# Holding back two tables and the weights, and gathering one more field in two pairs, in a 32-field embedding tower

## The chip, the cores and the metric

One core of a Trainium2 chip runs the whole kernel. The metric is the device time of one execution in microseconds, as the median of the runs. Engines are called PE (TensorE), DVE (VectorE), ACT (ScalarE), POOL (GpSimd) and SP (SyncE).

## What is computed

2048 samples, 32 fields. Each field has a table of 1000, 1250 or 12500 rows of 256 float32.

```python
e = jnp.stack([tbl_0[ids[:, 0]], ..., tbl_31[ids[:, 31]]], axis=1)     # 2048 x 32 x 256
dots = jnp.einsum('bnd,bmd->bnm', e, e)                                # pairs i < j: 496 per sample
h = jnp.concatenate([dots[:, iu, ju], dense_ctx], axis=1)              # 2048 x 512
h = jnp.maximum(h @ W_top1 + b_top1, 0.0)                              # 512
h = jnp.maximum(h @ W_top2 + b_top2, 0.0)                              # 256
y = h @ W_top3                                                         # 1
```

## The kernel before

The batch is 16 tiles of 128 samples, two tiles to a **pair**. For a tile the kernel needs the 32 embeddings of each sample with the 256 components on the partitions. There are two ways to that.

**Gathered fields.** POOL issues one indirect DMA for each field and tile (line 323), which brings 128 rows of 1 KB into one of 13 slots of `rows` (`RING`). PE turns them (line 337) in **quads** of four fields, each quad in two halves h = 0, 1 of 128 components; DVE copies half 0 and ACT half 1 from PSUM into `emb_t` (line 541). 26 fields are always gathered, so a tile has seven quads, numbered 0 to 6 in tile 0, 7 to 13 in tile 1, and so on; the seventh has two fields. Before POOL issues a gather into a slot that is in use, it waits for the semaphore `transposed[1]` of the quad that holds the slot (line 321). PE waits for `rows_loaded` of a quad before its first half (line 334).

**Selected fields.** The other six fields have tables of 1000 rows. SP loads each such table at the start (1000 KB, lines 275 and 276), ACT rounds it to `sel_high` (line 785, `high_table`), and DVE subtracts to get `sel_low` (line 618, `split_table`). A **job** then serves one field for a pair: DVE builds a one-hot matrix from the ids (line 635), PE multiplies it with the table in 32 matmuls (line 421, 16 for each half h), ACT and DVE copy the result into `emb_t` (line 549). Tables have places 0 to 5 in the order of loading (`table_place`); places 0 to 3 are the fields that pair 0 selects, places 4 and 5 the two fields that pair 0 gathers instead (`GATHERED[0] = 2`). In tiles 0 and 1 the seventh quad therefore has four fields.

From `emb_t` PE forms the dot products (line 361, four fills of 64 matmuls for a tile), DVE and ACT copy them out (line 556), DVE packs them, and three layers follow on PE (lines 383, 393, 401).

**Order.** Every engine has an order written out by hand. After tile 0's quads and the four jobs of pair 0 comes **period** t = 1 to 14 and then the last ones. Period t holds the dots and layers of tile t-1, the turning of tile t's quads (for even t also of tile t+1's first, for odd t > 1 without its first), and jobs for the next pair: two early jobs in an odd period, up to four late ones in an even one. The last late job stands around the turning of the seventh quad: half 0 before it, half 1 behind it, and then the next tile's first quad is turned. In period 1 the first early job stands right behind the first fill of dots, and it waits until its table has been split (line 413). DVE and ACT both wait for all weights and for `dense_ctx` before their first instruction of period 1 (lines 768, 769 and 893).

SP issues, in this order: ids, row numbers, for places 0 to 5 the ids of one job and then the table, both weight matrices, `dense_ctx`, and three small loads; later on the ids of each job and the stores of y.

Of the kernel before, what the change touches and what calls it, by code (L numbers as in the profile page):

```python
# [12 lines left out]
SPRAY = 16  # L13
TILED = 2
EARLY = 2
ROWS_AT_ONCE = 2
GATHERED = (2, 0, 0, 0, 0, 0, 0, 0)
SELECT_AFTER = (2, 3, 5, 6)


# [26 lines left out]
def build(nc, dense_ctx, ids, ids_by_field, table_row_numbers, tables, w1, b1, w2, b2, w3, y):  # L47
# [30 lines left out]
    def n_gathered(t):  # L78

        return n_rows + GATHERED[t // PAIR]  # L80

    rows_before = [sum(n_gathered(i) for i in range(t)) for t in range(tiles)]
    assert len(GATHERED) == tiles // PAIR and max(GATHERED) == GATHERED[0] <= quads * QUAD - n_rows

# [18 lines left out]
    def jobs(t):  # L103


        p = (t + 1) // PAIR
        if p >= tiles // PAIR:
            return []
        own = [(p, i) for i in range(GATHERED[p], n_sel)]
        return own if t == 0 else own[:EARLY] if t % PAIR else own[EARLY:]  # L110

    jobs_before = [sum(n_sel - GATHERED[q] for q in range(p)) for p in range(tiles // PAIR + 1)]

    def job_number(p, i):
        return jobs_before[p] + i - GATHERED[p]

# [9 lines left out]
    def table_place(i):  # L126

        return (i - GATHERED[0]) % n_sel

# [12 lines left out]
    with ExitStack() as ctx:  # L142
# [6 lines left out]
        def sem(name):  # L149
            return ctx.enter_context(nc.semaphore(name))  # L150
# [31 lines left out]
        def y_of(t):  # L182
            return hid2_of(t)[0:1, 0, :]
# [15 lines left out]
        def ids_of(p, i):  # L199

            return first_ids[:, i - GATHERED[0], :] if p == 0 else sel_ids[job_number(p, i) % 2][:]
# [34 lines left out]
        transposed = [sem(f"transposed{h}") for h in range(D_HALVES)]  # L236
# [22 lines left out]
        @block.sync  # L259
        def _(sp):  # L260
            def load_sel_ids(p, i):
                f = SELECTED[i]
                ids_of_pair = ids_by_field[f:f + 1, p * pair_cols:(p + 1) * pair_cols].to_broadcast([P, pair_cols])
                if p == 0:
                    sp.dma_start(ids_of(p, i), ids_of_pair).then_inc(first_ids_loaded[i - GATHERED[0]], DMA)
                else:
                    j = job_number(p, i)
                    if j >= jobs_before[1] + 2:
                        sp.wait_ge(onehot_built[1], j - 1)
                    sp.dma_start(ids_of(p, i), ids_of_pair).then_inc(sel_ids_loaded[j % 2], DMA)  # L270

            def load_table(n):
                table = tables[SELECTED[n]].rearrange("(c p r) w -> p c (r w)", p=select_rows, r=ROWS_AT_ONCE)
                raw = sel_raw[:, n, :].rearrange("p (c x) -> p c x", x=ROWS_AT_ONCE * width)
                sp.dma_start(raw[0:sprayed_rows], table[0:sprayed_rows]).then_inc(tables_loaded[n], DMA)
                sp.dma_start(raw[sprayed_rows:select_rows], table[sprayed_rows:select_rows]
                             ).then_inc(tables_loaded[n], DMA)

            sp.dma_start(ids_sb[:, 0, :], ids[0:P, :]).then_inc(ids_loaded[0], DMA)
            sp.dma_start(ids_sb[:, 1:tiles, :], ids[P:batch, :].rearrange("(t p) f -> p t f", p=P)  # L280
                         ).then_inc(ids_loaded[1], DMA)
            sp.dma_start(row_numbers[:], table_row_numbers).then_inc(numbers_loaded, DMA)
            first_jobs = jobs(0) + jobs(1)
            for n in sorted(range(n_sel), key=table_place):
                if table_place(n) < len(first_jobs):
                    load_sel_ids(*first_jobs[table_place(n)])
                load_table(n)
            sp.dma_start(w1_sb[:], w1.rearrange("(k p) n -> p k n", p=P)).then_inc(weights_loaded, DMA)
            sp.dma_start(w2_sb[:], w2.rearrange("(k p) n -> p k n", p=P)).then_inc(weights_loaded, DMA)
            sp.dma_start(ctx_sb[:], dense_ctx.rearrange("(t p) n -> p t n", p=P)).then_inc(ctx_loaded, DMA)  # L290
            with nc.allow_non_contiguous_dma(reason="columns of a few hundred words, once"):
                sp.dma_start(w3_sb[:], w3.rearrange("(k p) o -> p (k o)", p=P)).then_inc(weights_loaded, DMA)
                sp.dma_start(b1_sb[:], b1.rearrange("(k p) -> p k", p=P)).then_inc(weights_loaded, DMA)
                sp.dma_start(b2_sb[:], b2.rearrange("(k p) -> p k", p=P)).then_inc(weights_loaded, DMA)
            for job in first_jobs[n_sel:]:
                load_sel_ids(*job)
            for t in range(1, tiles + 1):
                sooner = 2 if t % PAIR else 1
                for job in jobs(t + 1)[:sooner]:
                    load_sel_ids(*job)  # L300
                sp.wait_ge(y_copied, t)
                sp.dma_start(y[(t - 1) * P:t * P, :].rearrange("s o -> o s"), y_of(t - 1)).then_inc(y_stored, DMA)
                for job in jobs(t + 1)[sooner:]:
                    load_sel_ids(*job)
            sp.wait_ge(y_stored, DMA * tiles)
# [23 lines left out]
        def _(pe):  # L329
# [97 lines left out]
            def odd_period(t):  # L427

                early = (jobs(t) + [None] * EARLY)[:EARLY]

# [177 lines left out]
        def _(dve):  # L608
# [44 lines left out]
            def odd_period(t):  # L653
                early = (jobs(t) + [None] * EARLY)[:EARLY]
                next_late = (jobs(t + 1) + [None])[0]

                def emb(at):
                    emb_copy(dve, 0, copy, quad_turned(t, at))

                dots_copy(dve, 0, copy, t - 1, 0)  # L660
                emb(0)
                build_onehot(early[1], 0)
                build_onehot(early[1], 1)
                emb(1)
                dots_copy(dve, 0, copy, t - 1, 1)
                emb(2)
                turn_dots(t - 1)
                turn_copy(dve, 0, copy, t - 1)
                emb(3)
                layer1_copy(dve, 0, bias_relu, t - 1)  # L670
                build_onehot(next_late, 0)
                emb(4)
                layer2_copy(dve, 0, bias_relu, t - 1)
                build_onehot(next_late, 1)
                emb(5)
                y_copy(t - 1)
                if t == 1:
                    emb(6)
# [97 lines left out]
        def _(act):  # L776
# [22 lines left out]
            def odd_period(t):  # L799
                early = (jobs(t) + [None] * EARLY)[:EARLY]  # L800

                def emb(at):
                    emb_copy(act, 1, copy, quad_turned(t, at))

                emb(0)
                dots_copy(act, 1, copy, t - 1, 0)
                emb(1)
                dots_copy(act, 1, copy, t - 1, 1)
                emb(2)
                if early[0]:  # L810
                    act.wait_ge(gram_done[0], t * fills_each)
                copy_selected(t, early[0])
                turn_dots(t - 1)
                turn_copy(act, 1, copy, t - 1)
                copy_selected(t, early[1])
                emb(3)
                layer1_copy(act, 1, bias_relu, t - 1)
                emb(4)
                layer2_copy(act, 1, bias_relu, t - 1)
                emb(5)  # L820
                if t == 1:
                    emb(6)
# [105 lines left out]
```

## Time and profile before

| what | value |
|---|---|
| median of 3 runs | 568.53 us (567.64 to 571.2) |
| the profiled execution, its own time | 572.52 us |
| its span, first to last instruction | 570.8 us |
| busy share PE, POOL, DVE, ACT | 91%, 72%, 66%, 47% |
| mean granted clock of TensorE | 0.985 |

The profiled execution lasted 1.72 us more than its span, and 3.99 us more than the median of the runs. Durations below come from it, and sums are made against its own time. A busy share counts only the time in which an engine executes; what POOL spends between two gathers is not in its share.

### The profile page before, as it was taken

Reading aid. Unit: us, or ns where it says so; the run is one execution under the profiler, and the core shown is the slowest. Engines: PE = TensorE matmul, PEld = TensorE weight load, DVE = VectorE, ACT = ScalarE, POOL = GpSimd, SP = SyncE. Lnnn points to the kernel's source line nnn. Section 1 sums busy time; section 2 is a strip of 40 time slices with the busy share of each in tenths; the row PEclk is TensorE's granted clock in tenths of the full one; section 3 lists DMA queues with packets and bytes.
Section 4 is the critical chain, followed back from the end, with each engine's and each line's share of the span. In section 5 each row is a group of like instructions: output and inputs, shape, how many; then the busy total and the mean of one; then the engine's idle time right before and its main releaser. Section 6 shows DMA issues by size and latency. Waiting matters only on the chain.

```text
span 570.8 us, 16707 instructions
## 1 busy us (share of the span) xinstructions
PE 522.1 (91%) x7304; PEld 500.1 (88%) x7304; DVE 376.8 (66%) x804; ACT 270.8 (47%) x405; POOL 408.6 (72%) x426
## 2 busy tenths in 40 slices
PE   0568998999999999999999999999999999899797
PEld 0468998999899998999899998999989998899786
DVE  1385976587675776767766866767766776656542
ACT  0444455345362554534654364645544445544641
POOL 6887777777777777777777777777777777767700
PEclk9998999999999999999999999999999999999798
DMA  8999434444334443444344434344443443443300
GB/s 185 259 248 263 112 107 121 111 130 123 115 110 120 128 116 114 118 122 123 113 113 117 133 115 119 104 126 125 115 120 113 120 124 103 116 106 99 107 11 1
DMA packets 36464, 70.30 MB, mean 123 GB/s; under 512 B 13024, under 2 KB 19440, under 8 KB 36392
## 3 DMA queue, kind: packets, MB, share of 16 engines
q0 software_dynamic: 20160, 55.08, 34.2%
q1 hardware_dynamic: 16232, 14.16, 10.3%
q8 instruction: 58, 0.95, 0.7%
q14 instruction: 14, 0.11, 0.1%
HBM read 69.20 MB, written 0.01 MB: 121 GB/s over the span
## 4 chain that ended last, share of the span: by engine, by line
PE 86%; POOL 5%; issue 3%; DMA 2%; ACT 2%; DVE 1%; DVEq 0%
PE sel_ps L421 30%; PE gram_ps L361 21%; PE tr_ps L337 15%; PE gram_ps L383 10%; POOL rows L323 5%; PE gram_ps L393 4%; DMA rows<-in_tbl,ids_sb 2%; PE gram_ps L401 1%; PE gram_ps L372 1%; PE tr_ps L383 1%; PE sel_ps L361 1%; PE tr_ps L361 1%; ACT emb_t L541 1%; DVE emb_t L541 0%; ACT dots L556 0%
## 5 line engine op out<-in xcount | busy, mean ns | idle before, releaser
L323 POOL DMA_INDIRECT rows<-in_tbl,ids_sb x420 | 407.9, 971 | 132.6 <-issue 123.4
L421 PE MATMUL sel_ps<-onehot,sel_high 125*128 125x256 f32 x736 | 189.1, 295 | 2.7 <-issue 2.3
L421 PE MATMUL sel_ps<-onehot,sel_low 125*128 125x256 f32 x736 | 182.2, 285 | 0.0
L541 ACT COPY emb_t<-tr_ps 128x512 f32<-128x512 f32 (+1 forms) x112 | 120.8, 1082 | 102.0 <-PE tr_ps L337 101.5
L421 PEld LDWEIGHTS sel_ps<-onehot,sel_high 125*128 125x128 f32 x736 | 142.6, 194 | 8.3 <-issue 5.7
L421 PEld LDWEIGHTS sel_ps<-onehot,sel_low 125*128 125x128 f32 x736 | 142.9, 194 | 0.0
L337 PE MATMUL tr_ps<-ident,rows 128*128 128x128 f32 x840 | 117.2, 282 | 26.8 <-DMA rows<-in_tbl,ids_sb 26.8
L541 DVE COPY emb_t<-tr_ps 128x512 f32<-128x512 f32 (+1 forms) x112 | 118.2, 1057 | 33.9 <-PE tr_ps L337 32.9
L361 PEld LDWEIGHTS gram_ps<-emb_t 128*64 128x64 f32 x3840 | 115.7, 138 | 15.4 <-issue 12.9
L361 PE MATMUL gram_ps<-emb_t 128*64 128x62 f32 x3840 | 120.5, 223 | 8.3 <-ACT emb_t L541 4.3
L635 DVE TENSOR_SCALAR onehot<-sel_ids,row_numbers 125x256 fp32r<-125x256 int32 x336 | 102.8, 373 | 34.4 <-PE sel_ps L421 34.4
L337 PEld LDWEIGHTS tr_ps<-ident,rows 128*128 128x128 f32 x840 | 97.2, 145 | 31.2 <-issue 17.2
L556 ACT COPY dots<-gram_ps 32x248 f32<-32x248 f32 x120 | 72.3, 602 | 68.6 <-PE gram_ps L361 64.8
L556 DVE COPY dots<-gram_ps 32x248 f32<-32x248 f32 x120 | 72.0, 600 | 37.9 <-PE gram_ps L361 33.8
L549 ACT COPY emb_t<-sel_ps 128x256 f32<-128x256 f32 x78 | 43.9, 650 | 45.7 <-PE sel_ps L421 45.7
L383 PE MATMUL gram_ps<-dots_t,w_sb 128*128 128x128 f32 x480 | 57.5, 279 | 0.0
L383 PEld LDWEIGHTS gram_ps<-dots_t,w_sb 128*128 128x128 f32 x480 | 56.3, 196 | 0.0
L393 PE MATMUL gram_ps<-dots_t,w_sb 128*128 128x128 f32 x240 | 29.4, 275 | 0.0
L393 PEld LDWEIGHTS gram_ps<-dots_t,w_sb 128*128 128x128 f32 x240 | 28.0, 192 | 0.1
L780 ACT ACTIVATE dots_t<-gram_ps,b_sb 128x128 f32<-128x128 f32 x30 | 9.4, 364 | 36.3 <-PE gram_ps L383 36.3
L642 DVE STREAM_TRANSPOSE dots_t<-dots 128x992 f32<-128x992 f32 x15 | 18.2, 1212 | 6.9 <-ACT dots L556 6.6
L618 DVE TENSOR_TENSOR sel_low<-sel_raw,sel_high 125x2048 fp32r<-125x2048 f32 x6 | 13.8, 2299 | 9.7 <-ACT sel_high L785 9.7
(48 smaller groups left out, 160.9 us busy)
## 6 DMA issues: line engine op xcount, KB each, us to landing
rows<-in_tbl,ids_sb POOLq DMA_INDIRECT x420
sel_raw<-in_tbl SPq DMA_DIRECT2D x6, 896.0 KB
sel_ids<-in_ids_by_field SPq DMA_DIRECT2D x42, 128.0 KB
w_sb<-in_W_top SPq DMA_DIRECT2D x1, 1024.0 KB
sel_raw<-in_tbl SPq DMA_DIRECT2D x6, 104.0 KB
dots_t<-in_ids_by_field SPq DMA_DIRECT2D x4, 128.0 KB, 12.7
w_sb<-in_W_top SPq DMA_DIRECT2D x1, 512.0 KB
ids_sb<-in_ids SPq DMA_DIRECT2D x1, 240.0 KB, 2.9
```

The lines of the kernel that those rows point to most:

```text
L323: pool.indirect_dma_start(out=rows[:, slot, :], out_offset=None, in_=tables[f], in_offset=bass.IndirectOffsetOnAxis(ap=ids_sb[:, t, f:f + ...
L337: last = nc.tensor.transpose(tr_ps[h][g % 2][:, j, :], rows[:, slot, h * P:(h + 1) * P], ident[:])
L361: last = nc.tensor.matmul(out[c * fields:(c + TILED) * fields, g, :], own.rearrange("p s f -> p (s f)"), own[:, :, 0:firsts], start=(h == ...
L383: last = nc.tensor.matmul(mlp_ps(t, k)[:, at:at + P], w1_sb[:, i, m * P:(m + 1) * P], feat_of(t)[:, i, :], start=(i == 0), stop=(i == k1 - 1))
L393: last = nc.tensor.matmul(mlp_ps(t, m)[:, 0:P], w2_sb[:, i, m * P:(m + 1) * P], hid1_of(t)[:, i, :], start=(i == 0), stop=(i == m1 - 1))
L421: last = nc.tensor.matmul(sel_ps[j % 2][:, h, :], table[:, i, c, h * P:(h + 1) * P], onehot[:, c, :], start=(c == 0 and table is sel_high) ...
L541: copy(emb_t[t % PAIR][:, h, :, at[0]:at[-1] + 1].rearrange("p (g s) f -> p f s g", s=QUAD), tr_ps[h][g % 2][:, 0:len(at), :].rearrange("p ...
L549: copy(emb_t[u][:, :, :, n_rows + i].rearrange("p h (g s) -> p h s g", s=QUAD), sel_ps[j % 2][:, :, u * P:(u + 1) * P].rearrange("p h (s g ...
L556: return copy(dots[own, :, fill * bank_groups:(fill + 1) * bank_groups].rearrange("p f g -> p g f"), gram_out(t, fill)[own, :, at:at + fir ...
L618: nc.vector.tensor_tensor(sel_low[:, n].rearrange("p c w -> p (c w)"), sel_raw[:, n, :], sel_high[:, n].rearrange("p c w -> p (c w)").bitc ...
L635: last = nc.vector.tensor_scalar(onehot[:, at, :], ids_of(*job)[0:select_rows, :], row_numbers[:, at:at + 1], None, ALU.is_equal)
L642: nc.vector.transpose(dots_t_of(t)[:, 0:firsts * fields], dots_of(t)).then_inc(dots_spread, 1)
```

## The change

SP waits, before the ids of the fifth job and the table of place 4, until PE has finished half 0 of five quads. All that SP would issue later stands behind that wait: the tables of places 4 and 5, the ids of two jobs, the weights, `dense_ctx` and the biases. And pairs 1 and 2 gather the first of the six selected fields (field 19) and select only five, so that each of their four tiles has one gather more, its seventh quad three fields, and each of the two pairs one job fewer.

```diff
 EARLY = 2
+TURNED_BEFORE_LATE_LOADS = 5
 ROWS_AT_ONCE = 2
-GATHERED = (2, 0, 0, 0, 0, 0, 0, 0)
+GATHERED = (2, 1, 1, 0, 0, 0, 0, 0)
...
             for n in sorted(range(n_sel), key=table_place):
+                if table_place(n) == len(jobs(0)):
+                    sp.wait_ge(transposed[0], TURNED_BEFORE_LATE_LOADS)
                 if table_place(n) < len(first_jobs):
                     load_sel_ids(*first_jobs[table_place(n)])
                 load_table(n)
```

The jobs of a pair are numbered from its first selected field: `jobs(t)` gives the fields from `GATHERED[p]` on, the first two to the odd period and the rest to the even one. So pair 1's early jobs, which were the fields at places 4 and 5, become those at places 5 and 0, and the job that disappears in pairs 1 and 2 is the fourth late one of periods 2 and 4.

## Rows read from the trace of the kernel before

**Rows 1.** The page, part 1: busy time, share, instructions.
```profile
PE 522.1 (91%) x7304; PEld 500.1 (88%) x7304; DVE 376.8 (66%) x804; ACT 270.8 (47%) x405; POOL 408.6 (72%) x426
```

**Rows 2.** The waits: who waited for whom, us in total, times, longest.
```profile
POOL rows L323 <- issue: 123.4, 405, 0.3
...
PE tr_ps L337 <- DMA rows<-in_tbl,ids_sb: 26.8, 5, 15.6
...
POOL rows L323 <- PE tr_ps L337: 7.6, 14, 1.9
```

**Rows 3.** The chain that ended last: start, duration; one job, two pair beginnings.
```profile
140.03 3.84 PE sel_ps L421 x32
...
191.15 2.08 PE gram_ps L361 x64
...
257.07 2.08 PE gram_ps L361 x64
```

**Rows 4.** The timeline of POOL: last gathers of quads 13, 35 and 41.
```profile
81.42 0.95 POOL L323 DMA_INDIRECT rows<-in_tbl,ids_sb  x1 [0.30 <-issue]
...
184.04 0.95 POOL L323 DMA_INDIRECT rows<-in_tbl,ids_sb  x1 [0.30 <-issue]
...
211.58 0.95 POOL L323 DMA_INDIRECT rows<-in_tbl,ids_sb  x1 [0.30 <-PE tr_ps L337]
```

**Rows 5.** The timeline of PE where quads 13, 35 and 41 are turned.
```profile
85.06 1.53 PE L337 MATMUL tr_ps<-ident,rows 128*128 128x128 f32 x12
...
190.08 1.04 PE L337 MATMUL tr_ps<-ident,rows 128*128 128x128 f32 x8
...
217.34 0.38 PE L337 MATMUL tr_ps<-ident,rows 128*128 128x128 f32 x2
218.05 0.60 PE L401 MATMUL gram_ps<-hid_t,w_sb 128*1 128x128 f32 x4 [0.33 <-ACT hid_t L780]
```

**Rows 6.** DMA issues: KB each, us from issue to landing.
```profile
ids_sb<-in_ids SPq DMA_DIRECT2D x1, 16.0 KB, 1.8
```

**Rows 7.** Groups by line, shapes apart: busy us, mean ns.
```profile
L541 ACT COPY emb_t<-tr_ps 128x256 f32<-128x256 f32 x14 | 8.9, 637 | 9.7 <-PE tr_ps L337 9.7
```

**Rows 8.** The timeline of POOL, start: first gather, and three of period 1.
```profile
2.93 1.14 POOL L323 DMA_INDIRECT rows<-in_tbl,ids_sb  x1 [1.56 <-DMA ids_sb<-in_ids]
...
56.64 2.27 POOL L323 DMA_INDIRECT rows<-in_tbl,ids_sb  x1 [0.31 <-issue]
...
63.92 0.94 POOL L323 DMA_INDIRECT rows<-in_tbl,ids_sb  x1 [0.30 <-issue]
```

**Rows 9.** The timeline of DVE: the splits of places 4 and 5, then period 1.
```profile
55.81 2.29 DVE L618 TENSOR_TENSOR sel_low<-sel_raw,sel_high 125x2048 fp32r<-125x2048 f32 x1 [1.80 <-ACT sel_high L785]
...
60.46 2.33 DVE L618 TENSOR_TENSOR sel_low<-sel_raw,sel_high 125x2048 fp32r<-125x2048 f32 x1
62.72 2.52 DVE L556 COPY dots<-gram_ps 32x248 f32<-32x248 f32 x4
```

**Rows 10.** The timeline of PE: quads 4, 5, 6; first early job; quad 7.
```profile
37.38 1.04 PE L337 MATMUL tr_ps<-ident,rows 128*128 128x128 f32 x8
43.45 1.97 PE L337 MATMUL tr_ps<-ident,rows 128*128 128x128 f32 x8 [5.03 <-DMA rows<-in_tbl,ids_sb]
...
51.80 1.10 PE L337 MATMUL tr_ps<-ident,rows 128*128 128x128 f32 x8 [1.33 <-DMA rows<-in_tbl,ids_sb]
...
59.54 0.39 PE L421 MATMUL sel_ps<-onehot,sel_high 125*128 125x256 f32 x1
...
61.66 1.04 PE L337 MATMUL tr_ps<-ident,rows 128*128 128x128 f32 x8
...
67.62 3.95 PE L361 MATMUL gram_ps<-emb_t 128*64 128x62 f32 x128
```

**Rows 11.** By window: busy us (instructions) of PE, PEld, DVE, ACT, POOL; granted clock, DMA share, GB/s.
```profile
38.50:43.40 4.90, 0.00 (x0) 0.00 (x0) 3.61 (x10) 1.02 (x2) 3.91 (x4) 0.78 1.06 251
43.40:48.10 4.70, 4.66 (x22) 4.66 (x23) 1.03 (x1) 2.65 (x2) 3.56 (x4) 0.50 1.06 212
```

## The prediction, made before the changed kernel was run

> **What bounds the kernel now.** I read the page's busy shares first: PE 91%, POOL 72% [rows 1]. That looks like a kernel with one bound, and the chain agrees at first sight, since nearly all of it after the start is PE. The waits show a second one. POOL has 405 gathers before which it waited only for its own "issue", 0.30 us each, and hardly any wait for PE: 7.6 us in 14 times, of which 0.3 each is the usual spacing, so 3.4 us in the whole run [rows 2]. A gather takes 0.95 us and the next begins 0.30 later [rows 4]: 1.25 us each. POOL therefore works without a break at 1.25 us per gather, and 52 gathers for a pair cost it 65.0 us. PE needs 257.07 - 191.15 = 65.9 us for a pair [rows 3]. The two are within 0.9 us. PE waits for rows only five times, all in the start (the last two are 5.03 and 1.33 us [rows 10]; the longest, 15.6, is the first [rows 2]). So PE sets the pace from about 52 us on, but POOL is right behind it.
>
> How close POOL is, is read by setting its timeline against that of PE. The last gather of quad 35 ends at 184.99 and PE turns that quad at 190.08; for quad 41 it is 212.53 and 217.34, 4.8 us apart [rows 4, 5]. A part of that is the landing. No row gives a gather's landing in this stretch. From above, quad 13's last gather ended at 82.37 and PE turned the quad from 85.6 on (the last 8 of the 12 transposes) without a wait [rows 4, 5], so it is 3.2 us or less. From below, the smallest load, 16 KB, landed 1.8 us after its issue began [rows 6]. I take 1.9, since 128 KB of an otherwise nearly idle queue is closer to that load than to a bound with unknown slack. **The slack of POOL at quad 41 is then 4.8 - 1.9 = 2.9 us** (1.6 if the landing takes 3.2).
>
> The Trainium skill's page "DMA: Bandwidth & Descriptors" (section "Anatomy of one DMA — SWDGE (gpsimd) path") fits a DMA from this path by 2.0 us plus bytes over 436 GB/s, an estimate of 2.3 us for 128 KB. The slack by it would be 2.5 us and the sum 0.4 us higher.
>
> **Part A, the exchange in pairs 1 and 2.** Each pair loses a job, 3.84 us of PE [rows 3], and gains two gathers and four transposes; eight transposes take 1.04 [rows 10], so 0.5. PE alone: 2 x (3.84 - 0.52) = 6.6 us less. The DVE and ACT work that goes with a job (one-hot, copies) lies beside PE and costs nothing here. POOL gets 4 x 1.25 = **5.0 us more**, and a pair costs it 54 x 1.25 = 67.5 us against PE's 65.9 - 3.3 = 62.6. So in both pairs POOL becomes the bound, and PE waits for rows until both are level again. From pair 3 on the old rates hold, 65.9 against 65.0, and PE goes on with whatever delay it has at the end of pair 2. The place to count it is quad 41, the last of pair 2:
>
> delay of PE = delay of POOL there - slack = 5.0 + s - 2.9,
>
> where s is what POOL loses or gains in the start (part B). At quad 41 a third field lengthens the turning and the copy before the next dots: copying two fields takes 0.64 us [rows 7], so 0.3, and 0.26 of transposes; the wait of 0.33 us for ACT in between [rows 5] disappears. I add 0.2. **Sum: 2.3 + s.** The last pair has no margin in which a delay of PE could vanish, since the chain there is PE's.
>
> **Part B, the hold in the start.** What it can give is time in the first 52 us: quads 5 and 6 wait for rows while the DMA engines are full (251 GB/s, share 1.06 [rows 11]). SP now stops until half 0 of quad 4 is turned, about 37.9 [rows 10]. Nothing else is queued on SP but the held loads, and their users are ACT and DVE (splits) and, for the weights, both engines' whole period 1. Quad 5's rows, issued by about 36.2, would land at about 38.5 instead of 43.4, so PE and the clock gain there. Before, its idle of 5.03 us was followed by a stretch at 0.50 granted clock, 1.2 GHz [rows 10, 11]. Quad 6's gathers are issued up to 43.3 and meet the released tables. Between no help (51.8) and an empty queue (45.4) I take 49.6, nearer to no help, since they run beside a full queue again. PE then idles some 5 us before quad 6, and the half clock comes one quad later than before. From quads 5 and 4 plus one job, I put its cost at 1 us. Tile 0 ends about 1.2 us earlier.
>
> Then comes what speaks against it. Pair 1's first early job is now the field at place 5, so PE waits in period 1 for the sixth split, where the fifth was enough. Before, the fifth ended at 58.1 and the job began at 59.54; the sixth ended at 62.79 [rows 9, 10]. 1.2 us earlier that is 61.6: PE is **2.1 us later** than before in period 1 (bounds: -0.5, where quad 6 gains 4 us, and +3.3 with no gain). The weights: after the release 2.0 MB of tables, 0.26 of ids, 1.5 of weights and 0.13 of context are to come, 3.9 MB. At 251 GB/s less the gathers' 128 KB in 1.25 us, 146 GB/s are left: 27 us from about 39.9, so 66.8. DVE began period 1 at 62.72 without a wait, and PE needs its first copy only at 67.62, 2.4 us after it ended [rows 9, 10]. So a start at 66.8 delays PE by 1.7 us, less than the split does; the two overlap.
>
> **What this does to POOL (s).** Gather 42 began at 63.92, 1.2 us after quad 7, whose slot it takes, had been turned [rows 8, 10]; a PE delay of 2.1 pushes POOL by 0.9. The second term: from 2.93 to 63.92 there are 41 gathers, 51.25 us by the rule of 1.25, and 60.99 passed: 9.7 us lost. Each long gather lies over a split of DVE and ends 0.8 us after it: the one from 56.64 ends at 58.91, the split at 58.10 [rows 8, 9]. Six splits, 1.6 us each. The first three keep their times; the other three move, and each can cost from about 1.0 to 2.3, depending on where it meets the gathers, against some 4.0 before for the three: s from -1.0 to +2.9, +0.9 in the middle. The two causes don't add (a late POOL has more margin at the slots). **s = 1.2.**
>
> The Trainium skill's page "SBUF — State Buffer" (section "Who interferes with whom") says that a DVE instruction with two SBUF inputs contends with a GpSimd instruction that reads SBUF, and the split has two. The trace agrees with it. By the other reading, a full DMA queue, the hold would shorten three gathers, which is a rival below.
>
> **Sum.** 2.3 + 1.2 = 3.5 us. Against the profiled execution: 572.52 + 3.5 = 576.0. That execution stands 4.0 above the median of the runs, so the forecast is 568.5 + 3.5 = **572.0 us**.
>
> **Rivals.**
> 1. *PE stays the bound.* Then Part A gives its full 6.6 us and the time is 562. For it: the chain of before is PE's. Against it: POOL would have to find 2.1 + s us that its timeline doesn't show. 6 in 100.
> 2. *The long gathers come from the DMA queue, not from DVE.* Then the hold takes away up to three of them, s = -4.8, and the delay is -2.5: 566.0. Against it: each ends 0.8 us after a split. 7 in 100.
> 3. *Slower: the held loads come too late.* The one mechanism is weights_loaded. Each us after 65.1 delays period 1, and beyond a PE delay of 1.2 also POOL, one for one, and nothing behind gives it back. With a landing at 70, PE is 4.9 late, s = 3.7, and the time is 568.5 + 6.0 = 574.5; it decides from 69.7 on, which takes 131 GB/s for the loads instead of 146. What adds to it is the clock: without the job's second half (1.9 us) PE reaches quad 35 at about 188.3, and its rows are there at 184.99 + 1.9 + 3.75 + s = 191.8, 3.5 us later. If the clock drops there as after the idle of 5.03, up to 2 us more. For it: both are near. 18 in 100.
> 4. *The hold does nothing*, because by 38 us the engines still work off what was issued. Then tile 0 ends as before, the split gives +3.3, s = 2.1, and the time is 572.9, inside the forecast.
>
> **How the numbers follow.** The forecast with rival 4 has 69 in 100: s from -1 to 3, landing 1.9 to 3.2, so 569.8 to 574. Rival 1 is all faster by over 1% (under 562.8). Rival 3 is slower by over 1% (over 574.2), and a piece of the forecast's upper end with it. About 1% is what a measurement of this kernel can tell from no change; its runs spread over 3.6 us. Faster 0.06, the same 0.74, slower 0.20. The range reaches down to rival 2 and up past rival 3 at 70: 566.0 to 576.5.
>
> **What the profile after would show.** PE waits for DMA rows outside the start, at quads 21, 27, 35 and 41, some 6 to 8 us in all (PE's 6.6 us handed back, and more), and none after quad 41. POOL's wait for PE falls. The distance between a gather's end and its turning is near 1.9 there and about 3 us smaller from pair 3 on. PE's first job of period 1 is released by DVE's sixth split near 61.6. Quad 5 is turned near 38.5, quad 6 near 49.6. DVE's first copy of period 1 is released by a load, near 66. Still six long gathers, each over a split. The prediction is wrong if POOL's last gather ends no later than before, if the waits at quads 35 and 41 are missing, or if period 1 begins earlier on all engines.

## The result, and the profile after the change

| | before | changed |
|---|---|---|
| median of 20 runs each | 567.96 us (565.18 to 572.92) | **574.63 us** (572.13 to 579.44) |
| ratio, 95% interval | | **1.0107** (1.0087 to 1.0127) |
| profiled execution, its span | 572.52, 570.8 us | 574.52, 572.8 us |

The change makes the kernel slower by 6.1 us (1.0107 of 567.96, interval 4.9 to 7.2). The forecast of 572.0 stood 3.5 above its median, so it had the direction and 3.5 of the 6.1 us. The measured 574.63 is inside the outer range of 566.0 to 576.5, but outside the 569.8 to 574 that had 69 in 100; it falls where the prediction had its slower rival (over 574.2, 20 in 100). Ratios here and below leave out the few executions that lasted over 1.5% longer than the fastest of their kernel.

The profiled execution of the changed kernel lies at its own median. That of before lies 4 us above, so the two spans differ by 2.0 us only. Two reasons can be seen in it. The clock was at half in the tail from 536.2 to 543.0 and again from 560.1 to 563.5 (in the changed kernel from 542.1 to 545.5 only), and there is a pause of PE with nothing to wait for, behind which the comparison shifts by 1.9 us:

```profile
489.23 0.68 PE L361 MATMUL gram_ps<-emb_t 128*64 128x62 f32 x14 [1.63 <-issue]
```

Spans are therefore useless for this comparison; what follows sets places of the program against each other (the same quad, the same gather), up to quad 42, ahead of these disturbances.

The page of the changed kernel: span, busy shares, and the chain that ended last by engine. Lines behind the SP edit have numbers higher by 3 (337 is 340).

```profile
span 572.8 us, 16571 instructions
...
PE 514.6 (90%) x7248; PEld 491.4 (86%) x7248; DVE 371.3 (65%) x788; ACT 268.9 (47%) x401; POOL 411.8 (72%) x430
...
PE 73%; POOL 15%; issue 6%; DMA 3%; ACT 2%; DVE 1%; DVEq 0%
```

POOL's busy share is 72% as before [rows 1], and yet the chain that ended last is now POOL for 15% and "issue", mostly the pauses between its gathers, for 6% of the span (5% and 3% before). A share over the whole span doesn't show an engine that is saturated for a quarter of it. The waits (total, times, longest) do:

```profile
POOL rows L326 <- issue: 122.9, 403, 0.3
...
PE tr_ps L340 <- DMA rows<-in_tbl,ids_sb: 32.5, 7, 15.7
...
POOL rows L326 <- PE tr_ps L340: 9.8, 20, 2.6
```

PE waits for rows seven times, five before [rows 2]. The waits outside the start are at quads 21, 27 and 35 (1.34, 0.36 and 5.44 us, 7.1 in all; 6 to 8 were forecast). Two signs of the forecast did not come: there is no wait at quad 41, and POOL's wait for PE rose, from 7.6 to 9.8 us, instead of falling. The timeline of PE in the start, for [rows 10]:

```profile
37.21 1.91 PE L340 MATMUL tr_ps<-ident,rows 128*128 128x128 f32 x16
...
49.77 1.97 PE L340 MATMUL tr_ps<-ident,rows 128*128 128x128 f32 x8 [5.80 <-DMA rows<-in_tbl,ids_sb]
...
57.38 2.08 PE L364 MATMUL gram_ps<-emb_t 128*64 128x62 f32 x64 [0.78 <-ACT emb_t L552]
61.78 0.38 PE L424 MATMUL sel_ps<-onehot,sel_high 125*128 125x256 f32 x1 [2.32 <-DVE sel_low L621]
```

Quads 4 and 5 are one row of 16 transposes: quad 5 is turned at 38.1, 5.4 us earlier, as foreseen. Quad 6 follows at 49.77, forecast 49.6. Then the first early job waits for the sixth split, and quad 7 stands at 63.79 against 61.66. DVE in the same stretch, for [rows 9]:

```profile
54.55 2.29 DVE L621 TENSOR_TENSOR sel_low<-sel_raw,sel_high 125x2048 fp32r<-125x2048 f32 x1 [2.60 <-ACT sel_high L788]
...
59.43 2.29 DVE L621 TENSOR_TENSOR sel_low<-sel_raw,sel_high 125x2048 fp32r<-125x2048 f32 x1
65.65 0.64 DVE L559 COPY dots<-gram_ps 32x248 f32<-32x248 f32 x1 [3.93 <-DMA b_sb<-in_b_top]
```

The sixth split ends at 61.72 (forecast 61.6), and period 1 of DVE is released by a load at 65.65 (66.8). POOL's gather 42, for [rows 8], and its last gathers of quads 13, 35 and 41, for [rows 4]:

```profile
65.10 0.95 POOL L326 DMA_INDIRECT rows<-in_tbl,ids_sb  x1 [2.55 <-PE tr_ps L340]
...
82.65 1.00 POOL L326 DMA_INDIRECT rows<-in_tbl,ids_sb  x1 [0.30 <-issue]
...
189.22 0.95 POOL L326 DMA_INDIRECT rows<-in_tbl,ids_sb  x1 [0.30 <-issue]
...
218.00 0.95 POOL L326 DMA_INDIRECT rows<-in_tbl,ids_sb  x1 [0.30 <-issue]
```

The last three end 1.28, 5.18 and 6.42 us later than before: s, read at quad 13, then 1.3 for each of the four added gathers. PE at quads 35 and 41, for [rows 5]:

```profile
186.62 1.71 PE L340 MATMUL tr_ps<-ident,rows 128*128 128x128 f32 x14
...
193.76 1.97 PE L340 MATMUL tr_ps<-ident,rows 128*128 128x128 f32 x8 [5.44 <-DMA rows<-in_tbl,ids_sb]
...
222.60 0.49 PE L340 MATMUL tr_ps<-ident,rows 128*128 128x128 f32 x3
223.31 0.60 PE L404 MATMUL gram_ps<-hid_t,w_sb 128*1 128x128 f32 x4 [0.22 <-ACT hid_t L783]
```

Quad 35 is 3.7 us later than before, quad 41 already 5.3. Between them lies this stretch, in the view by window (busy us of PE, PEld, DVE, ACT, POOL; granted clock, DMA share, GB/s):

```profile
188.00:194.00 6.00, 0.56 (x4) 0.32 (x3) 1.98 (x4) 2.34 (x4) 4.70 (x5) 0.71 0.47 134
194.00:198.00 4.00, 4.00 (x62) 3.67 (x63) 1.02 (x1) 1.02 (x1) 2.87 (x4) 0.58 0.35 98
```

PE did 0.56 us of work in 6, the clock fell to 1.2 GHz at 190.5 and stayed there until 197.3, and PE's next quad slipped by a further 1.6 us. The chain says why the wait was that long (start, duration):

```profile
188.91 0.30 issue
189.22 4.50 DMA rows<-in_tbl,ids_sb
193.72 0.04 issue
193.76 1.97 PE tr_ps L340 x8
```

The gather's instruction takes 0.95 of these 4.50 us, so the rows landed 3.55 after its end. At quads 21 and 27, where PE waited too, turning follows the last gather's end by 2.00 and 1.83 us. The difference of 1.6 us has no shown cause. SP issues two loads of ids from 183.59 on, but it does so at the same distance in the exchange alone (184.36), where turning follows by 2.32. At quad 41 it is 3.65, without a wait.

From quad 42 to 69 PE's delay is constant (5.6 to 5.75 us). At quad 70 it becomes 6.8, with a pause of 0.86 us that no wait explains, and at quad 98, behind the pause of before, 4.5. There is no further wait for rows. The distance between a gather's end and its turning is only 0.6 to 0.8 us smaller than before at quads 48 and 55, where the forecast had 3, since PE is nearly as late as POOL.

### The profile page after: what moved, and what is told of

Same layout as the page of the kernel before. It is cut to its first block, busy times and chain, and to the rows that moved or that the text cites. A ratio compares the mean times of both kernels' runs of the same rounds, so it can differ in the third digit from the quotient of the medians.

```text
span 572.8 us, 16571 instructions
## 1 busy us (share of the span) xinstructions
PE 514.6 (90%) x7248; PEld 491.4 (86%) x7248; DVE 371.3 (65%) x788; ACT 268.9 (47%) x401; POOL 411.8 (72%) x430
## 4 chain that ended last, share of the span: by engine, by line
PE 73%; POOL 15%; issue 6%; DMA 3%; ACT 2%; DVE 1%; DVEq 0%
PE sel_ps L424 25%; PE gram_ps L364 18%; POOL rows L326 15%; PE tr_ps L340 14%; PE gram_ps L386 8%; PE gram_ps L396 3%; DMA rows<-in_tbl,ids_sb 3%; PE gram_ps L404 1%; PE gram_ps L375 1%; ACT emb_t L544 1%; PE sel_ps L364 1%; PE tr_ps L386 1%; PE tr_ps L364 1%; DVE sel_low L621 0%; ACT dots L559 0%
## 5 line engine op out<-in xcount | busy, mean ns | idle before, releaser
L326 POOL DMA_INDIRECT rows<-in_tbl,ids_sb x424 | 411.1, 970 | 134.1 <-issue 122.9
L424 PE MATMUL sel_ps<-onehot,sel_high 125*128 125x256 f32 x704 | 180.2, 294 | 5.5 <-DVE sel_low L621 2.5
L424 PE MATMUL sel_ps<-onehot,sel_low 125*128 125x256 f32 x704 | 173.6, 285 | 0.0
L544 ACT COPY emb_t<-tr_ps 128x512 f32<-128x512 f32 (+2 forms) x112 | 121.2, 1088 | 110.9 <-PE tr_ps L340 104.1
L340 PE MATMUL tr_ps<-ident,rows 128*128 128x128 f32 x848 | 118.7, 283 | 34.0 <-DMA rows<-in_tbl,ids_sb 32.5
L424 PEld LDWEIGHTS sel_ps<-onehot,sel_high 125*128 125x128 f32 x704 | 136.1, 193 | 11.4 <-issue 6.2
L544 DVE COPY emb_t<-tr_ps 128x512 f32<-128x512 f32 (+2 forms) x112 | 118.4, 1063 | 40.1 <-PE tr_ps L340 39.2
L424 PEld LDWEIGHTS sel_ps<-onehot,sel_low 125*128 125x128 f32 x704 | 136.4, 194 | 0.0
L638 DVE TENSOR_SCALAR onehot<-sel_ids,row_numbers 125x256 fp32r<-125x256 int32 x320 | 97.7, 372 | 32.9 <-PE sel_ps L424 32.9
L552 ACT COPY emb_t<-sel_ps 128x256 f32<-128x256 f32 x74 | 41.6, 648 | 43.8 <-PE sel_ps L424 43.8
```

The costliest lines, as they stand in the source:

```text
L326: pool.indirect_dma_start(out=rows[:, slot, :], out_offset=None, in_=tables[f], in_offset=bass.IndirectOffsetOnAxis(ap=ids_sb[:, t, f:f + ...
L340: last = nc.tensor.transpose(tr_ps[h][g % 2][:, j, :], rows[:, slot, h * P:(h + 1) * P], ident[:])
L424: last = nc.tensor.matmul(sel_ps[j % 2][:, h, :], table[:, i, c, h * P:(h + 1) * P], onehot[:, c, :], start=(c == 0 and table is sel_high) ...
L544: copy(emb_t[t % PAIR][:, h, :, at[0]:at[-1] + 1].rearrange("p (g s) f -> p f s g", s=QUAD), tr_ps[h][g % 2][:, 0:len(at), :].rearrange("p ...
L552: copy(emb_t[u][:, :, :, n_rows + i].rearrange("p h (g s) -> p h s g", s=QUAD), sel_ps[j % 2][:, :, u * P:(u + 1) * P].rearrange("p h (s g ...
L638: last = nc.vector.tensor_scalar(onehot[:, at, :], ids_of(*job)[0:select_rows, :], row_numbers[:, at:at + 1], None, ALU.is_equal)
```

## The experiments

All ratios are to the kernel before on the same chip. Delays in us are to the profiled execution of before, at the same quad or gather; "quad 41" for POOL is the end of its last gather for it.

### The two halves alone

```diff
 e1_hold_only, against the changed kernel
-GATHERED = (2, 1, 1, 0, 0, 0, 0, 0)
+GATHERED = (2, 0, 0, 0, 0, 0, 0, 0)
 e2_exchange_only, against the changed kernel
-                if table_place(n) == len(jobs(0)):
-                    sp.wait_ge(transposed[0], TURNED_BEFORE_LATE_LOADS)
```

> SP holds back tables 4 and 5 and the weights as in the change, but pairs 1 and 2 gather none of the selected fields, as before. Theory (the exchange is the loss, POOL is the bound in pairs 1 and 2): tile 0 ends 1 to 2 us earlier, period 1 starts with the held weights at about 65.6 us, so PE is between 1 us early and 2 us late from period 1 on, and nothing behind it changes: 0.998 to 1.004 of before, no wait of PE for rows after the start. Rival (the late weights and the late sixth table are the loss): about the whole 6 us is here, 1.008 to 1.012. Rival (the hold gives its time back and the exchange takes more than 6 us): 0.990 to 0.995.

> Pairs 1 and 2 gather one field more and select one less, without the hold. Theory: the first early job waits for the sixth split, 3.3 us later than its start before, POOL loses some 1 to 2 us by it and 5.0 by the four gathers, and PE waits for rows at quads 21 to 41: 1.008 to 1.013 of before, the same as the whole change within 0.3%. Rival (the hold is the loss): 0.99 to 1.00, since PE has 6.6 us less to do.

**Hold alone:** 1.0025 (0.9997 to 1.0052). PE waits for rows only in the start, and quad 7 is late by 0.19, since the first early job needs only the fifth split. But PE is 1.3 to 1.6 late from quad 10 to quad 97, where the pause of before lies, without loss or gain between. The chain that ended last leads from half 0 of quad 4 over SP's queue to DVE's period 1 and there to PE (pieces in order of time; SP issues the ids of a job in L271, `dense_ctx` in L293, `W_top3` in L295, and the biases behind it):

```profile
37.44 0.46 PE tr_ps L340 x4
...
37.91 0.35 SPq L271
...
43.00 6.08 SPq L293
49.08 0.04 issue
49.12 11.75 SPq L295
...
61.42 3.48 DMA b_sb<-in_b_top
64.90 0.19 issue
65.10 0.65 DVE dots L559
...
77.00 0.45 DVE dots L588 x4
77.45 0.09 issue
77.54 0.63 PE gram_ps L375 x4
```

SP's queue stands for 18 us at two small loads, 128 KB and 1 KB, while the DMA engines are full with the tables and weights issued just before (share 1.05 to 1.14 from 43 to 61 us); that they wait for those is inferred. The last bias is issued at 61.42, and DVE begins period 1 at 65.10, where before it began at 62.72 [rows 9]. Before, the same bias had been issued at 56.37 and was there in time (timeline of SP):

```profile
43.31 12.51 SPq L292 DMA_DIRECT2D w_sb<-in_W_top  x1
...
56.37 0.51 SPq L294 DMA_DIRECT2D b_sb<-in_b_top  x1
```
DVE doesn't catch up in this period, and PE waits for its end (0.92 us at 77.54). What tile 0 won (quad 6 1.8 us earlier) is gone with that.

**Exchange alone:** 1.0083 (1.0046 to 1.0119). Quad 7 is late by 2.9, POOL at quad 41 by 7.2 and PE at quad 42 by 5.0. The two halves add up to 1.0108, the change gives 1.0107. So most of the loss is in the exchange. The hold gives nothing back; whether it takes a little more can't be told, as its interval includes 1.

### Twice the exchange

```diff
 e3_two_fields, against the changed kernel
-GATHERED = (2, 1, 1, 0, 0, 0, 0, 0)
+GATHERED = (2, 2, 2, 0, 0, 0, 0, 0)
```

> As the change, but pairs 1 and 2 gather two of the selected fields each instead of one. Theory (POOL is the bound there): another 4 x 1.25 = 5.0 us on POOL and no margin left, so 5 us more than the change: about 1.019 to 1.023 of before; PE waits for rows some 12 us more. Rival (PE is the bound, and what was lost is a stall of its own): another 6.6 us of PE goes, 0.998 to 1.002. The first early job then needs the first table only, so a period 1 that starts without the wait for the sixth split is no gain by the theory and a gain of 2 us by the rival.

1.0169 (1.0126 to 1.0211), under the 1.019 to 1.023 expected, though the interval reaches into it. PE has 6.6 us less work than with the change and the kernel is 0.6% slower still, so PE isn't the bound. POOL's last gather of quad 41 ends 11.5 us late (the change's 6.4 and about 1.28 for each of four more), PE at quad 42 is 9.9 late. PE waits for rows eleven times (waits):

```profile
PE tr_ps L340 <- DMA rows<-in_tbl,ids_sb: 41.6, 11, 15.9
```

Turning follows the gather's end by 1.8 to 1.9 us at each of quads 21, 27, 34, 35 and 41. That is the landing, read directly. PE's waits for rows are 9 us more than with the change, where 12 were expected.

### The last job after the wait

If the clock is lost because pairs 1 and 2 have no job left behind the seventh quad, moving the three late jobs from places 0, 1, 2 to 0, 1, 3 keeps it.

```diff
 e4_job_last, against the changed kernel
+    def late_jobs(t):
+        own = jobs(t)
+        return own[:2] + [None] + own[2:] if len(own) == 3 else (own + [None] * 4)[:4]
...
-                late = (jobs(t) + [None] * 4)[:4]
+                late = late_jobs(t)
...
+                if late[2] is None and late[3]:
+                    after = [late[1], late[3], None, next_early]
```

> As the change, but the three late jobs of periods 2 and 4 stand in the first, second and fourth place, so that the last one is still split around the turning of the seventh quad, and the hole in PE's work lies two quads earlier. Theory (in the change the hole of 5.44 us before quad 35 let the clock fall and cost 1.6 us, and a late landing beside a load of ids 1.6): the wait before quad 35 is 2 to 4 us, the clock stays at 1.0, and PE is 2 to 4 us late from pair 3 on instead of 5.3: 1.004 to 1.008 of before. Rival (only the count of gathers matters, clock and place do not): 1.0107 as the change.

1.0100 (1.0054 to 1.0146). The clock stayed at 1.0 as expected. The time did not come out as expected (1.004 to 1.008), nor did PE's delay, 5.6 instead of 2 to 4 us. In the view by window, where the changed kernel had 0.71 and 0.58 of the clock:

```profile
188.00:194.00 6.00, 3.04 (x25) 2.63 (x23) 3.37 (x9) 1.95 (x3) 4.48 (x6) 1.00 0.40 122
194.00:198.00 4.00, 3.99 (x80) 3.76 (x81) 2.04 (x4) 1.20 (x1) 3.09 (x4) 1.00 0.51 140
```

The wait at quad 35 was 1.62 us instead of 5.44. But this execution had a worse start: quad 7 was late by 4.0 instead of 2.1, and POOL at quad 41 by 8.4 instead of 6.4. PE at quad 42 was late by 5.6, which is 8.4 less 2.8, where slack and third field had given 2.7. It took the next run to see whether the start was the edit's doing.

### The change once more

> The changed kernel once more, unchanged, beside the others on the same chip. Theory: 1.009 to 1.012; in its profile the wait before quad 35 and the place of POOL at quad 13 (1.2 to 3.3 us late) may differ, since they depend on how the splits and the gathers meet in the start, and PE's delay at quad 42 follows them: POOL's delay there less 2.9 us, more if the clock fell. Rival (the delay is the same 5.3 whatever POOL does).

With nothing edited: 1.0149 (1.0106 to 1.0192), above the 1.009 to 1.012 expected though the two intervals of the same kernel overlap, and the bad start again. The first early job is released by the same split, 2.32 us after the fill of dots, as in the first trace. Here, however, the clock fell (timeline of PE, then the window):

```profile
62.21 0.58 PE L424 MATMUL sel_ps<-onehot,sel_high 125*128 125x256 f32 x1 [2.32 <-DVE sel_low L621]
...
64.30 0.41 PE L424 MATMUL sel_ps<-onehot,sel_low 125*128 125x256 f32 x1
64.51 0.41 PE L424 MATMUL sel_ps<-onehot,sel_high 125*128 125x256 f32 x1
```
```profile
62.00:66.00 4.00, 3.79 (x19) 3.79 (x20) 0.99 (x3) 0.00 (x0) 0.00 (x0) 0.57 0.35 50
```

The matmuls of the job begin every 0.21 us; at full clock, in the same job of the hold alone, every 0.12. Half a job is 16 of them: 1.5 us, and with a split 0.4 later that makes quad 7 late by 4.0 instead of 2.1. POOL's s was 3.2 and its delay at quad 41 8.4, PE's at quad 42 5.9. So the same program has s = 1.3 in one execution and 3.2 in another, and the expected s of 1.2 was the fortunate end. PE's delay at quad 42 is nearly the same in both (5.6 and 5.9), as the rival had it; what excludes that rival are other executions, with 4.1 (g4 below) and 9.9 (twice the exchange).

The start also varies without an exchange. Three of the kernels below (f1, f2 and f3) have the start of the kernel before, since they differ from it from pair 3 on at the earliest. They turn quad 7 at 61.81, 59.09 and 62.72 against its 61.66, and at quad 41 their PE is 0.3 late, 1.6 early and 1.4 late. So a delay of 1.5 us or less in a single trace says little, that of the hold alone included.

### The exchange elsewhere

If it is POOL's slack that decides, one exchange in a late pair, where POOL has gained 0.9 us per pair on PE, should cost nothing and perhaps gain.

```diff
 f1_pair5, f2_pair3 and f3_pairs56, each against the kernel before
-GATHERED = (2, 0, 0, 0, 0, 0, 0, 0)
+GATHERED = (2, 0, 0, 0, 0, 1, 0, 0)
+GATHERED = (2, 0, 0, 1, 0, 0, 0, 0)
+GATHERED = (2, 0, 0, 0, 0, 1, 1, 0)
```

> The kernel before with one change: pair 5 alone gathers one of the selected fields (no hold). Theory: PE saves 3.3 us there, POOL gets 2.5 more, and since POOL's slack at pair 5's last quad is about 7.3 - 1.9 = 5.4 us in the trace of before, nearly all is kept, less what the last tile's quads (3.6 us from the gather's end to the turning) take back: 2.5 to 3.2 us less, 0.9945 to 0.9955 of before. No wait of PE for rows in pair 5. Rival (an exchange costs wherever it stands): 1.002 to 1.005.

> The kernel before with pair 3 alone gathering one selected field. Theory: the slack at quad 55 is 5.4 - 1.9 = 3.5 us against the 5.8 that PE's saving and POOL's gathers take together, so PE waits some 2 us for rows and keeps 2.5 - 3.5 + 0.2 = 0.8 us of gain: 0.997 to 1.000. Rival (place does not matter): the same as pair 5 within 0.1%.

> The kernel before with pairs 5 and 6 gathering one selected field each. Theory: PE saves 6.6, POOL gets 5.0, together 11.6 against a slack of 5.4 to 5.8 and the 3.4 us that POOL waits for slots, so PE waits for rows in pair 6 and in the last tile: 0 to 1.5 us of gain, 0.9975 to 1.001. Rival (PE is the bound late in the kernel): 6.6 us of gain, 0.988 to 0.990.

**Pair 5:** 0.9985 (0.9952 to 1.0019), where 0.9945 to 0.9955 were expected. In its trace PE turns from 0.9 late to 1.8 early across the pair, 2.7 of the 3.3 us. By quad 97 it has given back 0.3, and in the last tile it waits for rows for 0.59 and 0.54 us. There is also a wait of 1.08 us in pair 5, where none was expected. What is left can't be told from nothing by the timing. **Pair 3:** 0.9997 (0.9967 to 1.0027); of 3.3 us PE keeps 0.3 (1.6 us early before the pair, 2.0 at quad 62), its waits at quads 49 and 55 end 2.1 and 1.9 after the gathers. **Pairs 5 and 6:** 1.0041 (1.0011 to 1.0070), slower, against the expectation. The second exchange finds the slack spent, and the wait costs more than itself (timeline, window):

```profile
453.17 1.97 PE L337 MATMUL tr_ps<-ident,rows 128*128 128x128 f32 x8 [3.37 <-DMA rows<-in_tbl,ids_sb]
```
```profile
452.00:458.00 6.00, 4.83 (x63) 4.51 (x64) 1.02 (x1) 1.02 (x1) 4.61 (x5) 0.50 0.42 119
```

After 3.37 us of idle the clock was at half from 451.8 to 458.7, and PE went from 1.2 us early at quad 91 to 1.2 late at quad 92. But this execution was already 1.6 late before pair 5, from its start. By its trace the two exchanges together cost nothing, so the 0.4% that the timing shows isn't explained by it.

### Keeping the clock up with matmuls nobody reads

PE multiplies the identity into a PSUM buffer that is free at that point; these results go nowhere. g1 and g4 fill the waits of the changed kernel, g2 and g3 those of the kernel before (g3 with pair 5's exchange too).

```diff
+            def keep_busy(k, count):
+                for _ in range(count):
+                    nc.tensor.matmul(gram_ps[k][:, 0:P], ident[:], ident[:], start=True, stop=True)
...
+                if t == 1:                          (g1, g4: before the first early job)
+                    keep_busy(1, 16)
...
+                if late[0] and not late[3]:         (g1, g4: before quads 21 and 35; g3 with 8)
+                    keep_busy(1, 16)
...
+                keep_busy(0, {6: 32}.get(g, 0))             (g4: before quad 6)
+                keep_busy(0, {5: 24, 6: 16}.get(g, 0))      (g2, g3: before quads 5 and 6)
```

> The change plus matmuls on constants whose result nobody reads, 16 in PE's wait before the first early job of period 1 and 16 between the seventh quad and the next in periods 2 and 4 (1.8 us each at the full clock, inside waits of 2.3 to 5.4 us). Nothing else is different. Theory (the clock falls in those waits and PE is then late by its own work, not by its rows): the clock stays at 1.0 from 70 us to the last tile, PE's delay at quad 42 is POOL's delay there less 2.7 to 2.9 us (against 1.0 us less in the first profile), and the time is 1.5 to 2.5 us under the change: 1.007 to 1.010 of before. Rival (POOL's gathers alone set it): the same as the change, 1.0107 to 1.015.

> The change with all three fillings, the one of the start 32 matmuls before quad 6, where PE waits 5.8 us. Theory: another 1 to 1.5 us less in tile 0 than with two, but the first early job still waits for the sixth split and the weights still land near 65.5, so period 1 begins at most 1 us earlier: 1.005 to 1.009 of before. Rival (the start was only the clock): 1.000 to 1.003.

> The kernel before plus 24 such matmuls before quad 5 and 16 before quad 6, in PE's waits for rows of the start, and no other change. Theory: the clock stays at 1.0 there, job 2 takes 3.9 us instead of 5.1, tile 0 ends 1 to 2 us earlier, and since PE sets the pace up to the end 1 to 1.5 us of it are left (POOL's slack at quad 13 is 1.3 us): 0.997 to 0.999 of before. Rival (the start waits for DMA alone): 1.000.

> The kernel before with the start filled as in the one beside it, pair 5 gathering one field, and 8 such matmuls in the hole of that pair. Theory: the gains add, 1 to 1.5 us from the start and about 2 from pair 5: 0.993 to 0.996 of before. Rival (the last tile's rows take all back): 0.998 to 1.000.

The expectation of g1 took 1.8 us for 16 such matmuls. They take twice that, with two records for each matmul (timeline of PE, g1):

```profile
59.99 3.84 PE L336 MATMUL gram_ps<-ident 128*128 128x128 f32 x32
```

**Change filled (g1):** 1.0120 (1.0065 to 1.0175), where 1.007 to 1.010 were expected. The clock stayed at 1.0 from 54.8 to the tail, but the fills lasted longer than the waits that they were to cover. The sixth split ended at 62.33, and the job began at 63.58, behind the fill; quad 7 is 3.9 late by that, and s = 3.1 at the full clock. Before quad 21 turning follows the gather's end by 3.75. So it doesn't tell the clock's share, since the fill costs about what it saves. **Filled before quad 6 too (g4):** 1.0115 (1.0063 to 1.0168), at a mean clock of 0.997. Its fill before the job ended in time (job at 61.98, split at 61.68), and its trace has s = 1.8, POOL late by 6.9 at quad 41, PE by 4.0 there, turning 1.92 after the gather's end. The time is nevertheless no better than that of the change, within intervals of 1%; 1.005 to 1.009 were expected. **Start of before filled (g2):** 1.0036 (1.0007 to 1.0064). The windows of its start

```profile
41.00:48.00 7.00, 7.00 (x63) 7.00 (x62) 2.56 (x4) 2.89 (x2) 5.42 (x6) 1.00 1.03 237
48.00:54.00 6.00, 6.00 (x55) 6.00 (x54) 5.58 (x10) 2.04 (x4) 4.78 (x5) 1.00 1.05 319
```

have the full clock where before had 0.50 [rows 11], and quad 7 comes at 61.81 against 61.66. So the full clock brought nothing with these fills. That the half clock cost nothing isn't shown: quad 6 is turned at 51.97, right behind the fill and without a wait for rows, so the fill may have used up what the clock gave. Why the kernel is 0.4% slower, where 0.997 to 0.999 were expected, stays open. **That and pair 5's exchange (g3):** 1.0025 (0.9993 to 1.0056), where 0.993 to 0.996 were expected. No version here is measurably faster than the kernel before.

## Why the prediction was right in kind and short in size

**Right: POOL becomes the bound, and PE's delay is POOL's less the slack.** The profiled executions that carry one exchange in pairs 1 and 2, with both engines' delays:

| | POOL, s | POOL, quad 41 | PE, quad 41 | difference | PE, quad 42 |
|---|---|---|---|---|---|
| last job after the wait | 3.3 | 8.4 | 5.5 | 2.9 | 5.6 |
| all filled (g4) | 1.8 | 6.9 | 4.0 | 2.9 | 4.1 |
| change filled (g1) | 3.1 | 8.2 | 5.4 | 2.8 | 6.1 |
| change once more | 3.2 | 8.4 | 5.6 | 2.8 | 5.9 |
| exchange alone | 2.1 | 7.2 | 4.7 | 2.5 | 5.0 |
| the change | 1.3 | 6.4 | 5.3 | 1.2 | 5.6 |

The first three had the full clock at quad 35, the other three half of it for 3.4 to 6.8 us. With twice the exchange the difference is 2.9 too (11.5 and 8.6). So the slack of 2.9 holds in five of the seven executions, and in the change itself PE is later than POOL makes it. The third field adds 0.1 to 0.3 at quad 42 (0.7 in g1), forecast 0.2. The landing of 1.9 was right, but for quad 35. So were the 5.0 us for four gathers (5.1), the absence of any recovery behind pair 2, the start up to the sixth split, and the six long gathers. The wait at quad 41, named as a sign, is missing in the change: PE was already later than the rows.

**The step that failed: the sum 2.3 + s, in two terms.** First, **s = 1.2**. It was 1.3 in the first trace, and 2.1 to 3.3 in the three other executions with the single exchange and no fill. What sets it can be read. Gather 42 begins at 65.10 after a wait of 2.55 us for quad 7, before at 63.92 without one [rows 8], and in all seven executions with an exchange s is PE's delay at quad 10 less 0.84 us. So the first term of the forecast was the whole of s, with 0.84 of room instead of 1.2. The second term, what the splits cost the gathers, added nothing: POOL's gather 41 ended at 62.55, before at 63.62 (the starts and waits of gather 42 give both), so POOL came earlier than before and then waited for the slot.

The prediction priced the wait for the sixth split at its length and didn't ask what the clock does behind it. Where the clock fell after these 2.3 us, the job behind it took 1.5 us more, PE was 4 late in two executions (2.9 in a third, whose tile 0 had ended earlier) instead of 2.1, and POOL, which waits for the slots, followed.

Second, **the place where PE waits longest**. The step took a landing of 1.9 and full clock at quad 35; in the first trace the rows took 3.5 us, and the clock fell after an idle of 5.44, 1.6 us each. At quad 35 POOL's 5.2 less the slack there (5.1 - 1.9 = 3.2) would have made PE 2.0 late; the landing made that 3.7 and the clock 5.3. At quad 41 POOL alone asked for 3.5 (6.4 less 2.9), so PE kept its 5.3 and had no wait there. Either of the two alone would have added 0.2 us at most at quad 41; together they added 1.8. The prediction had seen a gap of 3.5 us there and up to 2 us of clock, and booked them under the slower rival, at 18 in 100, though nothing in that step depended on late weights. So the two terms stand in for each other: with s = 3.2 and no loss at quad 35 the sum is 5.5, with s = 1.3 and the loss it is 5.4, and both are in the interval of 4.9 to 7.2.

The 0.6 us left to 6.1 isn't assigned; it is less than the spread between executions. Over all of them the mean granted clock was 0.983 for the change and 0.990 for the kernel before (20 and 68 executions), some 19 and 11 us at half. Within one of the two kernels a us more at half goes with 0.3 to 0.5 us more time. As an estimate from these, 2 to 4 of the 6.1 us go along with the clock; that is a correlation, and no run separates it. The inner range, too, was added up too narrow: with s = 3 and a landing of 3.2 the forecast's own terms give 575.1, not 574.

**The hold.** Forecast as a gain of 1.2 in tile 0 that is lost by the split and the weights. By itself it measured 0.25% slower, with an interval that includes no change, and its trace shows 1.3 us, within what the start varies by. The weights were there at 65.1 and 65.65, earlier than the 66.8 worked out, and yet in the trace of the hold alone they cost something: the step looked at DVE's first copy alone, which has 2.4 us of room, while the whole of DVE's period 1 stands behind it and the chain reaches PE at its end, at 77.54.

**The rivals.** PE as the bound fell with the doubled exchange. Shorter gathers through an emptier queue fell: there are still six long ones, and each ends 0.8 us after a split, wherever the hold moved it (rows below). The slower rival named the right second half, the clock, and the wrong first one: weights at 70, which came at 65.65. That the hold does nothing was wrong; quad 5 was 5.4 earlier.

**Not tried:** a version with more than 13 slots, where POOL wouldn't wait for quad 7, and one in which the splits don't meet the gathers. By the rows above the second should leave s as it is, but neither was run. Open is also why the clock fell behind the 2.3 us idle in three executions and not in the first.

## What to carry to other kernels

Before work is moved from one engine to another, set both timelines against each other at the last place where they meet and take off the landing: that distance (here 2.9 us), not the busy share (72%, before and after), is what the other engine can still take. Where the two rates are nearly even, an exchange can pay only as far as the slack has grown by then. In pairs 1 and 2 it lost, in pairs 3 and 5 alone the timing shows neither gain nor loss, and in pairs 5 and 6 together it measured 0.4% slower. And an idle of TensorE that a change creates has two prices, its length and the half clock of what comes next; the second belongs into the sum as soon as the first is there. It isn't always paid: in the change once more half clock behind quad 35 cost nothing at quad 41, where the rows came later still.

## What the runs showed of the hardware that I had not expected

**A gather that meets a split waits for it.** The timeline of POOL in the changed kernel, its six longest gathers (the other 418 take 0.95 on average, 411.1 less these 14.2 us):

```profile
25.51 1.90 POOL L326 DMA_INDIRECT rows<-in_tbl,ids_sb  x1 [0.30 <-issue]
30.21 2.34 POOL L326 DMA_INDIRECT rows<-in_tbl,ids_sb  x1 [0.30 <-issue]
36.62 2.53 POOL L326 DMA_INDIRECT rows<-in_tbl,ids_sb  x1 [0.30 <-issue]
43.21 2.46 POOL L326 DMA_INDIRECT rows<-in_tbl,ids_sb  x1 [0.30 <-issue]
54.74 2.93 POOL L326 DMA_INDIRECT rows<-in_tbl,ids_sb  x1 [0.30 <-issue]
60.48 2.07 POOL L326 DMA_INDIRECT rows<-in_tbl,ids_sb  x1 [0.31 <-issue]
```

The splits begin at 24.29, 29.45, 36.04, 42.57, 54.55 and 59.43 and take 2.29: each gather ends 0.8 us after one of them, whether the two began 0.2 or 1.2 us apart. The Trainium skill's page "SBUF — State Buffer" (section "Who interferes with whom") has the rule that a DVE instruction with two SBUF inputs contends with GpSimd's reads. The trace agrees: none of the six gathers ends before its split, and each ends 0.8 us after it.

**A landing can double.** It is 1.8 to 2.0 us after the gather's end at quads 21 and 27 of the change and at five quads with two fields, 3.5 at quad 35. The exchange alone has the same loads of ids beside that quad and 2.3. It is one case without a shown cause.

**The clock after an idle.** It fell in or behind PE's idles of 5.44 us (the change), 4.12 (the exchange alone), 3.85 (twice the exchange) and 3.37 (pairs 5 and 6), behind 2.3 us in three executions out of four with that wait and without a fill, and in the change once more behind 1.98 and even 0.93. It then stayed at 1.2 GHz for 3.4 to 10.2 us. Idles of 1.3 to 1.7 us before quad 21 left it at 2.4 GHz in four executions, and 0.93 to 0.94 did at the same place as above in the others. So the same idle of the same program can have either outcome. Matmuls into a free buffer held the clock at 2.4 GHz, and gained nothing here: several of these fills lasted longer than the wait they stood in, and no wait here has a constant length.
